# Another order for the last quarter of a sequence layer: projections, residuals, squares and turns, with private tiles for later rows and the last tile in halves

**Trace summary.** The page is one execution under the profiler, slowest core; times in us unless marked ns, Lnnn a source line. Parts: engine busy times, 40 slices in busy tenths (PEclk is TensorE's granted clock), DMA queues, the critical chain, the costliest instruction groups (busy, mean ns, idle before and its releaser), DMA issues.

```text
span 261.3 us, 3633 instructions; the slowest of 8 cores (255.2 to 261.3 us)
## 1 busy us (share of the span) xinstructions
PE 219.3 (84%) x1056; PEld 100.7 (39%) x1056; DVE 200.0 (77%) x330; ACT 173.6 (66%) x249; POOL 34.9 (13%) x61
## 2 busy tenths in 40 slices
PE   0024769599999399999999999999999999996891
PEld 0023234334444144544444444444444444442340
DVE  0389727589997899879999998889999899661131
ACT  0265567834679999999864888778567664379221
POOL 2542000200100000000000311243421110013000
PEclk9999997979999889999999999999999999999799
DMA  5999999999883119509436095324966652632623
GB/s 71 271 227 164 148 168 173 171 320 242 226 161 58 24 48 341 97 11 333 101 93 271 0 323 96 67 43 140 328 188 197 155 151 92 242 107 53 162 83 161
DMA packets 30490, 41.19 MB, mean 158 GB/s; under 512 B 22403, under 2 KB 22403, under 8 KB 30086
## 3 DMA queue, kind: packets, MB, share of 16 engines
q1 hardware_dynamic: 26000, 24.13, 32.5%
q0 software_dynamic: 4176, 16.78, 30.5%
q10 hardware_dynamic: 294, 0.05, 0.1%
HBM read 35.70 MB, written 8.39 MB: 169 GB/s over the span
## 4 chain that ended last, share of the span: by engine, by line
PE 71%; DMA 14%; ACT 8%; issue 3%; POOL 2%; DVE 1%; ACTq 0%; DVEq 0%; SPq 0%; POOLq 0%
PE ps L465 21%; PE ps L402 20%; PE ps L430 11%; DMA ws<-w_scan 9%; PE ps L445 9%; PE ps L416 7%; DMA xs<-x 3%; PE ps L460 2%; ACT xn L584 1%; PE ps L388 1%; ACT xn L582 1%; DMA xnT<-xn 1%; ACT xn L644 1%; POOL xs L321 1%; ACT bt L662 1%
## 5 line engine op out<-in xcount | busy, mean ns | idle before, releaser
L402 PE MATMUL ps<-xnT,ws 128*128 128x512 bf16 x256 | 62.5, 402 | 8.1 <-ACT xnT L592 4.4
L465 PE MATMUL ps<-w,xnT 128*128 128x512 bf16 x256 | 59.5, 387 | 3.7 <-DMA xnT<-xn 3.7
L402 PEld LDWEIGHTS ps<-xnT,ws 128*128 128x128 bf16 x256 | 25.8, 102 | 41.4 <-issue 15.9
L465 PEld LDWEIGHTS ps<-w,xnT 128*128 128x128 bf16 x256 | 25.3, 99 | 35.7 <-issue 6.8
L388 PE MATMUL ps<-ident_sb,xn 128*128 128x128 bf16 x128 | 11.0, 241 | 24.4 <-ACT xn L572 22.4
L416 PE MATMUL ps<-w,w 128*128 128x512 bf16 x128 | 30.2, 393 | 0.3 <-ACT w L630 0.3
L445 PE MATMUL ps<-wpb,hT 128*128 128x512 bf16 x128 | 29.9, 379 | 0.0
L430 PE MATMUL ps<-w,w 128*128 128x512 bf16 x128 | 28.8, 379 | 0.0
L662 ACT ACTIVATE bt<-ps 128x1024 f32<-128x1024 f32 x16 | 16.2, 1014 | 17.2 <-PE ps L465 17.2
L604 ACT ACTIVATE ab<-ps 128x1024 f32<-128x1024 f32 x16 | 16.4, 1022 | 15.0 <-PE ps L402 15.0
L340 POOL TENSOR_SCALAR ve<-ss 128x1 f32<-128x1 f32 x16 | 6.9, 431 | 110.2 <-ACT xn L644 110.2
(11 more groups left out here) (86 smaller groups left out, 310.1 us busy)
## 6 DMA issues: line engine op xcount, KB each, us to landing
w<-w_ffn POOLq DMA_DIRECT2D x8, 512.0 KB, 8.6
xs<-x POOLq DMA_DIRECT2D x2, 2048.0 KB, 29.8
xs<-x SPq DMA_DIRECT2D x2, 2048.0 KB, 9.4
y<-xs SPq DMA_DIRECT2D x8, 512.0 KB, 3.4
xs<-x SPq DMA_DIRECT2D x4, 512.0 KB, 10.0
xs<-x POOLq DMA_DIRECT2D x4, 512.0 KB, 9.7
ws<-w_scan POOLq DMA_DIRECT2D x4, 512.0 KB, 20.5
w<-w_ffn1t POOLq DMA_DIRECT2D x2, 1024.0 KB, 33.0
```

The source lines that it names most:

```text
L402: mm = e.matmul(pair("m", q, h, ep)[:, 512 * e2:512 * (e2 + 1)], ws[:, job, e2, g, :], xnT[:, q % 2, g, :], start=(g == 0), stop=(g == 7))
L465: mm = e.matmul(pair("f", q, jt)[:, 512 * c:512 * (c + 1)], xnT[:, q % 2, g, 128 * jt:128 * (jt + 1)], w123[:, g, 512 * c:512 * (c + 1)], ...
```

**Timings so far.**

| what | before |
| --- | --- |
| time, median of 3 runs | 261.86 us (261.51 to 262.55) |
| time of the profiled execution | 262.84 us |
| its span, slowest core (core 3) | 261.3 us |
| spans of the 8 cores | 255.2 to 261.3 us |
| TensorE matmul busy (PE) | 219.3 us, 84% |
| VectorE busy (DVE) | 200.0 us, 77% |
| ScalarE busy (ACT) | 173.6 us, 66% |
| GpSimd busy (POOL) | 34.9 us, 13% |

**Reference program.**

```python
def attn(x):                       # residual is x itself
    xn = rms_norm(x)
    M = (xn @ W_m.T).reshape(B, T, k, 2, 2)
    M = M / maximum(sqrt(sum(M**2, axis=(-2, -1))), 1e-6)
    S = parallel_prefix_matmul(M)  # S[t] = M[t] @ ... @ M[0]
    h = (S @ v_vec).reshape(B, T, 2 * k)
    return x + out_scale * (h @ W_proj.T)

def ffn(x):
    return tanh(x @ W1 @ W2 @ W3 + bias)

x = x + attn(layernorm(x))
x = x + ffn(layernorm(x))
```

**Patch.** Six things change, all of them at the last piece but the fourth. TensorE runs `proj(3, 0..2)` before `ffn(2, 3)` and `proj(3, 3)` after it; VectorE runs `residual(3, 0..2)` before `last_add(2, 3)`. ScalarE takes tile after tile through `moments` and `apply2` in pairs, with `tanh(2, 3)` later. SyncE's queue turns the tiles 0 and 1 before `store(2, 3)`. The tiles n = 8 to 15 write their second norm to places of their own (in `w12`, which is no longer read once `fold2` is done), each with a semaphore of its own, in place of the three places of `xn`. The last tile (n = 15) signals TensorE's first half by itself, and `tanh`, `last_add` and `store` take it in halves of 512 columns.

```diff
@@ -45,7 +45,7 @@
         ("f2", 7), ("p", 1, 1), ("f", 0, 0), ("p", 1, 2), ("f", 0, 1), ("p", 1, 3),
         ("f", 0, 2), ("p", 2, 0), ("f", 0, 3), ("p", 2, 1), ("f", 1, 0), ("p", 2, 2),
         ("f", 1, 1), ("p", 2, 3), ("f", 1, 2), ("f", 1, 3), ("f", 2, 0), ("f", 2, 1),
-        ("f", 2, 2), ("p", 3, 0), ("f", 2, 3), ("p", 3, 1), ("p", 3, 2), ("p", 3, 3),
+        ("f", 2, 2), ("p", 3, 0), ("p", 3, 1), ("p", 3, 2), ("f", 2, 3), ("p", 3, 3),
         ("f", 3, 0), ("f", 3, 1), ("f", 3, 2), ("f", 3, 3),
     ]
     return order
@@ -171,8 +171,9 @@
         s1_ready, cast_done, scan_done = sem("s1_ready"), sem("cast_done"), sem("scan_done")
         sq2_ready, r2_ready, xn2_ready = sem("sq2_ready"), sem("r2_ready"), sem("xn2_ready")
         v2_ready = sem("v2_ready")
-        tr = [sem(f"transposed{i}") for i in range(3)]
+        tr = [sem(f"transposed{i}") for i in range(11)]
         y_ready = sem("y_ready")
+        half_full, half_read = sem("half_full"), sem("half_read")
         y_out = [sem(f"y_out{q}") for q in range(NQ)]
         v_step, a_step, g_step = sem("v_step"), sem("a_step"), sem("g_step")
 
@@ -202,11 +203,11 @@
 
         def xn2(n):
 
-            return xn[:, n % 3, :]
+            return xn[:, n % 3, :] if n < 8 else w12[:, n - 8, :]
 
         def turned2(n):
 
-            return tr[n % 3], 16 * (n // 3 + 1)
+            return (tr[n % 3], 16 * (n // 3 + 1)) if n < 8 else (tr[n - 5], 16)
 
         def scaled(i):
 
@@ -253,6 +254,13 @@
                     in_=xn2(n)).then_inc(turned2(n)[0], 16)
 
             def store(q, jt):
+                if q == 3 and jt == 3:
+                    for c in range(2):
+                        e.wait_ge(y_ready, 16 + c)
+                        sl = slice(512 * c, 512 * c + 512)
+                        e.dma_start(out=y_v[q, :, jt // 2, jt % 2, sl],
+                                    in_=xslot(q, jt)[:, sl]).then_inc(y_out[q], 16)
+                    return
                 e.wait_ge(y_ready, 4 * q + jt + 1)
                 e.dma_start(out=y_v[q, :, jt // 2, jt % 2, :],
                             in_=xslot(q, jt)).then_inc(y_out[q], 16)
@@ -283,14 +291,17 @@
             store(1, 2)
             turn(2, 3)
             store(1, 3)
-            for jt in range(4):
+            for jt in (0, 1, 2):
                 store(2, jt)
-            for jt in range(4):
-                turn(3, jt)
+            turn(3, 0)
+            turn(3, 1)
+            store(2, 3)
+            turn(3, 2)
+            turn(3, 3)
             for jt in range(4):
                 store(3, jt)
             for q in range(NQ):
-                e.wait_ge(y_out[q], 64)
+                e.wait_ge(y_out[q], 80 if q == 3 else 64)
 
 
         def pool_program(e):
@@ -466,6 +477,8 @@
                                       xnT[:, q % 2, g, 128 * jt:128 * (jt + 1)],
                                       w123[:, g, 512 * c:512 * (c + 1)],
                                       start=False, stop=(g == 7))
+                    if n == 15 and c == 0:
+                        mm.then_inc(half_full, 1)
                 mm.then_inc(sem_full("f", q, jt), 1)
 
             e.wait_ge(id_in, 16)
@@ -537,10 +550,10 @@
             ffn(1, 3)
             for jt in (0, 1, 2):
                 ffn(2, jt)
-            proj(3, 0)
+            for jt in (0, 1, 2):
+                proj(3, jt)
             ffn(2, 3)
-            for jt in (1, 2, 3):
-                proj(3, jt)
+            proj(3, 3)
             for jt in range(4):
                 ffn(3, jt)
 
@@ -639,7 +652,9 @@
                 n = 4 * q + jt
                 wait_read(e, "p", q, jt)
                 step(e.activation(nm[:, n:n + 1], xsum[:, n:n + 1], AF.Copy, scale=-1.0 / D))
-                if n >= 3:
+                if n == 8:
+                    wait_full(e, "f2", 7)
+                elif 3 <= n < 8:
                     e.wait_ge(*turned2(n - 3))
                 e.activation(xn2(n), xslot(q, jt), AF.Square,
                              bias=nm[:, n:n + 1],
@@ -656,6 +671,18 @@
 
             def tanh(q, jt):
                 n = 4 * q + jt
+                if n == 15:
+
+                    e.wait_ge(y_ready, n - NBT + 1)
+                    for c in range(2):
+                        if c:
+                            wait_full(e, "f", q, jt)
+                        else:
+                            e.wait_ge(half_full, 1)
+                        sl = slice(512 * c, 512 * c + 512)
+                        e.activation(bt[:, n % NBT, sl], pair("f", q, jt)[:, sl],
+                                     AF.Tanh).then_inc(half_read, 1)
+                    return
                 wait_full(e, "f", q, jt)
                 if n >= NBT:
                     e.wait_ge(y_ready, n - NBT + 1)
@@ -806,12 +833,14 @@
             cast(3)
             tanh(2, 2)
             moments(3, 0)
+            moments(3, 1)
+            apply2(3, 0)
+            apply2(3, 1)
+            moments(3, 2)
             tanh(2, 3)
-            apply2(3, 0)
-            for jt in (1, 2, 3):
-                moments(3, jt)
-            for jt in (1, 2, 3):
-                apply2(3, jt)
+            moments(3, 3)
+            apply2(3, 2)
+            apply2(3, 3)
             for jt in range(4):
                 tanh(3, jt)
 
@@ -1036,6 +1065,13 @@
 
             def last_add(q, jt):
                 n = 4 * q + jt
+                if n == 15:
+                    for c in range(2):
+                        e.wait_ge(half_read, c + 1)
+                        sl = slice(512 * c, 512 * c + 512)
+                        e.scalar_tensor_tensor(xslot(q, jt)[:, sl], xslot(q, jt)[:, sl], br[:, n:n + 1],
+                                               bt[:, n % NBT, sl], OP.add, OP.add).then_inc(y_ready, 1)
+                    return
                 wait_read(e, "f", q, jt)
                 e.scalar_tensor_tensor(xslot(q, jt), xslot(q, jt), br[:, n:n + 1],
                                        bt[:, n % NBT, :], OP.add, OP.add).then_inc(y_ready, 1)
@@ -1213,10 +1249,10 @@
             leaf_add(3)
             last_add(2, 1)
             last_add(2, 2)
-            residual(3, 0)
+            for jt in (0, 1, 2):
+                residual(3, jt)
             last_add(2, 3)
-            for jt in (1, 2, 3):
-                residual(3, jt)
+            residual(3, 3)
             for jt in range(4):
                 last_add(3, jt)
```

**Estimate beforehand.** TensorE was taken to bound the middle and to be starved at the end by the last piece's chain. Gains of 3 and 1.1 us make 4.1, or 2.2 if a clock falls; between these 258.6 us, range 256.6 to 260.8.

**Effect.** Run time went down by 1.5%.

The changed kernel takes 258.81 us against 261.86 us before (medians of five executions each); the ratio is 0.9854 with a 95% interval of 0.9814 to 0.9895, so 1.0% to 1.9% faster. Two of the five executions ran with a lower clock on one die (289 and 291 us); they are left out of the ratio but not of the median, and the other three took 258.15, 258.20 and 258.81 us. So the gain is 3.05 us by the recorded medians, and 3.7 us against the middle one of these three.

The account below looks back on a forecast made before the run.

Parts of the forecast that it names:

- The main cause: Last piece: the second apply2 stands behind all three later squares, so TensorE's second ffn waits 2.35 us for its turn.
- No gap between the first and second ffn, the third paying: Last piece: second ffn follows the first without a gap; the third starts at about 245.4 us, TensorE idle about 2.7 us.
- The clock: Last piece: if a core's clock still falls after the new gap, 1.85 us goes back and 2.2 us is left.
- the tail: Last tile: halving it takes half of the closing 1.28 us addition and of an equal-sized tanh off, 1.1 us.
- The 3 us of the order: Last piece: under the new order the third ffn starts at about 245.4 instead of 248.4 us, a gain of 3 us.
- its sum of 4.1 us: End of the kernel: 3 us from the earlier third ffn and 1.1 us from halving the last tile.
- The rival: Last piece: fourth tile's ScalarE work delays third and fourth turns 2 us, clock falls: 261.7 us; same 0.13, slower 0.05.

**Why the prediction was right.**

The prediction was 258.6 us, from 256.6 to 260.8; measured were 258.81 us, 3.05 us less than before by medians and 2.8 to 4.9 us less by the interval of the ratio. The mechanism was right, one term of the sum was by the traces about twice too large, and the number came out partly by luck.

**The main cause: ScalarE takes the second tile's apply2 ahead of the squares of tiles 3 and 4.** The prediction named it: the second turn stood behind all three later squares, and TensorE waited 2.35 us for it. With that one move put into the kernel before, and nothing else, the time fell from 261.84 to 259.59 us, 2.25 us of the 3.05; the time from the first projection of the last piece to the last matmul fell by 1.94 of the 2.31 us that the whole change brings there. With ScalarE's old order put back into the changed kernel the time was 262.19 us, against 262.40 us before on that chip: the projections and residuals that were pulled ahead, the queue's order, the places and the halves bring nothing together beside ScalarE's old order, under which the first apply2 waits for a tanh whose ffn now stands two projections further back.

**No gap between the first and second ffn, the third paying.** This came as forecast. The second ffn follows the first without a wait on all cores. The third, which was to pay because its apply2 stands behind the fourth tile's square, was to start 21.9 us after the first projection of the last piece (245.4 against 223.5 us), and starts 21.4 to 21.6 us after it. TensorE's idle time on waits for turns was to fall from 3.7 to 2.7 us and fell to 2.1 to 2.3 us.

**The clock.** The prediction left open whether a core would still fall to the lower clock, and took a middle between 4.1 us and 2.2 us of gain. None fell: 0 of 8 cores in the profile, against 4 of 8 before, where the second ffn took 5.30 us instead of 3.61. Part of that ffn ran at the lower of the clock's two levels, 1.2 instead of 2.4 GHz: the granted clock of 242 to 246 us was 0.57 to 0.70 on these four cores and 1.00 on the others. That 1.7 us (the prediction had 1.85, from bars of two views) is a price of idle time was shown by filling TensorE's gaps with bias matmuls that are overwritten: no core fell, all eight took 3.61 us for that ffn, and the kernel before took 260.97 us instead of 261.84. The Trainium skill ("TensorE: Matmul & The Clock Gate", What's actually happening) says that the gate's ratio follows how busy the array has been recently; the filler agrees, since it changed only that.

**The step that was mis-sized: the tail.** The prediction took 1.1 us for the last tile's halves and put nothing for its stores. The last addition does end 1.0 us sooner after the last matmul (1.54 instead of 2.56 us), but the stores behind it last 3.59 us instead of 3.12 in the mean, and 4.38 us on the slowest core. With the last tile whole again, and all else changed, the stores lasted 3.19 us and the time was 259.30 us: by the traces the halves bring about 0.6 us, by the medians 0.5 to 1.1. Half a store is not stored in half the time: the two of 256 KB landed 3.1 us (core 5) to 4.6 us (core 2) after issue, those of 512 KB before in 2.6 us, and with the last tile whole again in 2.6 to 4.3 us. Why they land late was not tried. The Trainium skill ("DMA: Bandwidth & Descriptors", Anatomy of one DMA — SWDGE (gpsimd) path) counts a fixed part for each DMA that does not shrink with its size; its fit is for another issuing path, and these landings, taken while other stores were under way, agree only in that the smaller ones are no faster.

**The 3 us of the order** were worked out on core 3, whose clock had fallen, so they hold the clock's recovery too; between the two slowest cores that stretch did shrink by 3.26 us. In the mean over eight cores the stretch from the first projection of the last piece to the last matmul shrank by 2.3 us (31.31 to 29.00): 1.45 us of it on cores at full clock, the rest from clocks that no longer fall. With about 0.55 us of the tail this makes 2.9 us, next to the 3.05 us measured. No core fell, so by its own terms the prediction should have come out at its sum of 4.1 us. The interval of the ratio does not exclude that, but by the traces the sum was too high, and the middle between it and a fall that did not come happened to lie right.

**The rival** that I priced at 261.7 us, third and fourth turns 2 us late and a falling clock, did not come. That a late turn and a falling clock together can cost the whole gain was seen with ScalarE's old order in the changed kernel: there it was the first turn, 3.3 us later, the clock fell on seven cores, and the time was 262.19 us.

**What stays open.** The earlier projections and residuals and the queue's new order were not tried alone with the new ScalarE order; the two kernels nearest to that differ by 0.15 us in the stretch (29.37 with ScalarE's order alone, 29.22 with all orders, halves and three places), and their times, 259.59 and 259.33 us, cannot be told apart. The queue's order may have a share: before, the first turn was issued 0.44 us after its apply2 had ended, behind a store, and took 3.7 us to land; after it was 0.09 and 3.1 us. Each kernel's clock and stretches come from one profiled execution. The 0.9 us by which the last piece started sooner in the mean of these profiles was not the change's: the kernel's first projection, 50 us ahead of anything changed, was already 0.9 us early (140.70 to 139.79 us).

**What to carry to other kernels.**

Where a drained pipeline ends in one chain per tile, look at the order in which the shared engine takes the tiles: send the first tiles all the way through before the later tiles' first steps, until TensorE has enough work to cover the rest. Where the granted clock falls after a gap, add its price to the gap (here 1.7 us behind a wait of 2.3). Before the last result is split, look at what its stores do: the part of the gain that was won in the last arithmetic can be given back there (0.4 of 1.0 us here). And before a difference is explained, look whether it was there ahead of the first changed instruction.

**What the runs showed that I had not expected.**

The clock fell after little idle time: 1.3 and 2.3 us of waiting around one ffn brought it down on four of eight cores of the same execution (5.30 us for 16 matmuls of 512 columns, at a granted clock of 0.57 to 0.70 in 242 to 246 us) and not on the other four, with the same waits. With 0.5 and 1.7 us, in the changed kernel, it fell on none. With ScalarE's old order put back, one wait of 3.8 us brought it down on seven of eight, in the ffn right behind it.

With the last tiles back in the three shared places, a wait on ScalarE that was long fulfilled stood between a small copy and the square behind it, and the start of the one lay 0.06 us further from the start of the other (0.35 instead of 0.29 us). That the wait itself takes it is argued, not shown.
